# A Perceiver layer: the value projection's first step by heads, weights loaded ahead, the last store awaited later, and self-attention's first normalisation moved

### What does this kernel compute?

```python
x = x + xattn(layernorm(x), ctx)        # x 64x32x512, ctx 64x257x256, 16 heads of 128
#   q = rmsnorm(x @ Wq) * gq;  k = rmsnorm(ctx @ Wk) * gk;  v = ctx @ Wv
#   softmax(q k' / sqrt(128)) @ v, then @ Wo   (2048 -> 512)
x = x + attn(layernorm(x))              # 512 wide, 16 heads of 32, Wqkv, Wproj, bproj
#   attention runs over the 32 tokens of one batch entry
x = x + moe(layernorm(x))               # 8 experts, the best 2 of each token, hidden 352, SiLU
```

### What does the change do?

- `attend`: the final wait for the stores to `values_scratch` goes out; the queue of `project_values` does it before its own loads. Two pieces of Wo (1 MB each) are loaded during the last pair of entries.
- `project_values`, first step: the high and low halves of `u` are made head by head (four of each, a quarter of the size), and TensorE waits head by head.
- `project_values`, last block: VectorE takes the statistics of the first two tiles of `x_res` and normalises them, GpSimd makes the root, and the first piece of Wqkv is loaded, into buffers that outlive the stage (`first_norm`, `first_moments`, `first_piece`).
- `self_attend` starts with the transposes of that block; its own normalisation begins with block 1, its loads with piece 1. Semaphore counts follow.

```diff
--- before.py
+++ after.py
@@ -722,11 +722,12 @@
                             for c in range(CC):
                                 sp.dma_start(u_in[n][:, :, c, :], first_values[:, :, c, n * P:(n + 1) * P]
                                              ).then_inc(u_loaded, 16)
+                        for place, rows in wo_ahead:
+                            sp.dma_start(place, rows).then_inc(wo_loaded, 16)
                 by_pairs(sp, one, 2)
                 store(B // 2 - 1, 1)
-                for s in stored:
-                    sp.wait_ge(s, 16 * B // 2)
                 sp.wait_ge(u_loaded, 16 * 2 * CC)
+                sp.wait_ge(wo_loaded, 16 * len(wo_ahead))
 
             @block.tensor
@@ -1166,20 +1178,21 @@
             @block.sync
             def _(sp):
                 def load(i, n):
-                    if after(i, n, 2):
-                        sp.wait_ge(u_lo, HG * i + n - 1)
+                    if isinstance(i, int) and i == 0 and n == 2:
+                        sp.wait_ge(first_lo, 4)
+                    else:
+                        sp.wait_ge(u_lo, HG * i + n - 2)
                     for c in range(CC):
                         sp.dma_start(u_in[n % 2][:, :, c, :],
                                      in_blocks[i + n // HG, :, :, c, 4 * Q * (n % HG):4 * Q * (n % HG + 1)]
                                      ).then_inc(u_loaded[n % 2], 16)
 
                 def load_piece(k):
-                    if k >= 2:
-                        sp.wait_ge(w_lo, k - 1)
+                    sp.wait_ge(w_lo, k - 1)
                     sp.dma_start(raw_piece(k), wo_groups[k]).then_inc(piece_in[k % 2], 16)
 
-                for k in range(2):
-                    load_piece(k)
+                for s in values_stored:
+                    sp.wait_ge(s, 16 * B // 2)
 
                 def block_of(i):
@@ -1192,12 +1205,19 @@
                         if isinstance(i, int) and i == 0 and n + 2 < HG:
                             load_piece(n + 2)
                 each_block(sp, block_of)
+                sp.dma_start(first_piece[:, :, :],
+                             wqkv_t.rearrange("(c p) n -> p c n", p=P)[:, :, 0:first_piece.shape[2]]
+                             ).then_inc(piece_ahead, 16)
+                sp.wait_ge(piece_ahead, 16)
 
             @block.tensor
             def _(pe):
                 def through_wv(i, n):
-                    pe.wait_ge(u_lo, HG * i + n + 1)
+                    if after(i, n, 1):
+                        pe.wait_ge(u_lo, HG * i + n)
                     for h in range(4):
+                        if not after(i, n, 1):
+                            pe.wait_ge(first_lo, h + 1)
                         bank = ps_o[n % 2 * 2 + h // 2]
                         if h % 2 == 0 and after(i, n, 2):
@@ -1238,7 +1258,8 @@
             @block.scalar
             def _(act):
                 def piece_high(k):
-                    act.wait_ge(piece_in[k % 2], 16 * (k // 2 + 1))
+                    if k >= 2:
+                        act.wait_ge(piece_in[k % 2], 16 * (k // 2))
                     act.activation(half_of_piece(k, 0), raw_piece(k), ACT.Copy).then_inc(w_hi, 1)
 
@@ -1255,8 +1276,10 @@
                                        ps_o[n % 2 * 2 + j][:, :].rearrange("p (h w) -> p h w", h=2),
                                        ACT.Copy).then_inc(o_hi, 1)
 
-                for n in range(2):
-                    u_high(0, n)
+                for h in range(4):
+                    act.activation(u_hl[0][0][:, :, :, h * Q:(h + 1) * Q], u_in[0][:, :, :, h * Q:(h + 1) * Q],
+                                   ACT.Copy).then_inc(first_hi, 1)
+                u_high(0, 1)
 
@@ -1296,8 +1319,12 @@
                                           ps_y[t][:, :].unsqueeze(1), x_in[:, t:t + 1, :],
                                           ALU.add).then_inc(y_added, 1)
 
-                for n in range(2):
-                    u_low(0, n)
+                for h in range(4):
+                    part = slice(h * Q, (h + 1) * Q)
+                    dve.wait_ge(first_hi, h + 1)
+                    dve.tensor_tensor(u_hl[0][1][:, :, :, part], u_in[0][:, :, :, part],
+                                      u_hl[0][0][:, :, :, part].bitcast(F32), ALU.subtract).then_inc(first_lo, 1)
+                u_low(0, 1)
 
@@ -1309,11 +1336,32 @@
                             u_low(i, n + 2)
                         if n == 0 and after(i, n, 1):
                             add(i - 1)
+                        if isinstance(i, int) and i == LAST and n == 1:
+                            dve.wait_ge(y_added, T)
+                            for t in range(T):
+                                dve.bn_stats(stats[:, t, :], x_res[:, t, :]).then_inc(x_stats, 1)
+                            dve.wait_ge(x_stats, T)
+                            dve.memset(spare[:, :], 0.0)
+                            for t in range(T):
+                                dve.bn_aggr(first_moments[:, t, :], stats[:, t, :]).then_inc(x_moments, 1)
+                        if isinstance(i, int) and i == LAST and n == HG - 1:
+                            dve.wait_ge(x_root, 1)
+                            for t in range(T):
+                                dve.tensor_scalar(first_norm[:, t, :], x_res[:, t, :], first_moments[:, t, 0:1],
+                                                  x_var[:, t, 1:2], ALU.subtract, ALU.mult).then_inc(x_normed, 1)
                 each_block(dve, block_of)
                 add(LAST)
 
-
-def self_attend(nc, wqkv_t, x_res, mixed, ident, minus_half, eps):
+            @block.gpsimd
+            def _(pool):
+                pool.wait_ge(x_moments, T)
+                pool.tensor_tensor(x_var[:, :, 0], first_moments[:, :, 1], eps[:, 0:1].to_broadcast([P, T]),
+                                   ALU.add).then_inc(x_eps, 1)
+                pool.wait_ge(x_eps, 1)
+                pool.tensor_tensor(x_var[:, :, 1], x_var[:, :, 0], minus_half[:, 0:T], ALU.pow).then_inc(x_root, 1)
+
@@ -1341,7 +1389,7 @@
         stats = mem.sbuf("stats", [P, T, 6])
         moments = mem.sbuf("moments", [P, T, 2])
         x_var = mem.sbuf("x_var", [P, T, 2])
-        x_norm = mem.sbuf("x_norm", [P, T, M])
+        x_norm = first_norm
...
+        piece[0] = first_piece[:, :, :]
@@ -1414,7 +1463,7 @@
         with nc.Block() as block:
             @block.sync
             def _(sp):
-                for j in range(PIECES):
+                for j in range(1, PIECES):
                     if j >= RING:
                         sp.wait_ge(w_lo, j - RING + 1)
...
             def _(act):
                 def piece_high(j):
-                    act.wait_ge(piece_in[j % RING], 16 * (j // RING + 1))
+                    if j > 0:
+                        act.wait_ge(piece_in[j % RING], 16 * (j // RING + (j % RING > 0)))
...
                                   probs[:, :, :].rearrange("p h q -> p (h q)")).then_inc(probs_turned, 1)
 
-                norm_stats(0)
-                norm_apply(0)
                 piece_low(0)
                 x_low(0)
...
                         pool.wait_ge(own_by_pool, 2 * tile + b - 1)
 
-                root(0)
                 for o in own[0:2]:
                     pool.memset(o[:, :, :], 0.0).then_inc(own_zeroed, 1)
@@ -2550,20 +2596,30 @@
         eps = mem.sbuf("eps", [P, 1])
         logits = mem.sbuf("logits", [P, TILES, E])
         shared_constants(nc, ident, minus_half, eps)
+        values_stored = [mem.sem(f"values_stored{i}") for i in range(2)]
         queries(nc, a["x"], a["wq"], a["wk_t"], a["gq"], a["gk"], scores_scratch, ident, minus_half, eps)
...
                 wv_hl = ahead.pair("wv", [P, C // P, a["wv"].shape[1]])
                 u_in = [ahead.sbuf(f"u_in{i}", [P, 8, C // P, P]) for i in range(2)]
+                wo_groups = a["wo"].rearrange("(g h d) m -> g d h m", h=4, d=P)
+                wo_places = [x_res[:, TILES - 4 * (i + 1):TILES - 4 * i, :] for i in range(2)]
                 attend(nc, a["ctx_t"], a["ctx_rows"], a["ctx_last"], last_parts, a["last_t"], a["wk"],
-                       scores_scratch, values_scratch, a["wv"], wv_hl, u_in,
+                       scores_scratch, values_scratch, a["wv"], wv_hl, u_in, list(zip(wo_places, wo_groups)), values_stored,
                        x_res[:, :, :].rearrange("p t m -> p (t m)"), ident, minus_half, eps)
-                project_values(nc, a["x"], a["wo"], values_scratch, wv_hl, u_in, x_res)
+                first_mem = Memory(nc, first, "first")
+                first_norm = first_mem.sbuf("norm", [P, 2, M], side="right")
+                first_moments = first_mem.sbuf("moments", [P, 2, 2], side="right")
+                first_piece = first_mem.sbuf("piece", [P, M // P, 2 * P], side="right")
+                project_values(nc, a["x"], a["wo"], a["wqkv_t"], wo_groups, wo_places, values_scratch, values_stored,
+                               wv_hl, u_in, x_res, first_norm, first_moments, first_piece, minus_half, eps)
```

(48 more changed lines are left out.)

### What did one profiled run look like?

How to read it: one execution, slowest core, us unless ns; L and a number is a source line. 1 busy time by engine, 2 the same in 40 slices (tenths; PEclk the granted TensorE clock), 3 DMA queues, 4 the chain that set the end, 5 groups by cost and what they waited for, 6 DMA issues and landing times. The chain is left out here.

```text
span 2472.9 us, 43627 instructions
## 1 busy us (share of the span) xinstructions
PE 2317.6 (94%) x13811; PEld 1994.1 (81%) x13811; DVE 1546.6 (63%) x3993; ACT 1156.7 (47%) x2266; POOL 1118.0 (45%) x961
## 2 busy tenths in 40 slices
PE   6999969999999999999999999889998997858997
PEld 5888858888888888888888888678887886647986
DVE  6555555666666666666666666654444766575674
ACT  4333334555555555555555555543332443214664
POOL 3444435665666666666666666400001111124775
PEclk9999989999999999999999999989998999878999
DMA  4434341222222222222222222375451000644665
GB/s 151 122 119 121 117 155 61 91 77 77 90 90 77 77 90 90 77 77 90 90 77 77 90 90 77 120 218 138 129 152 60 1 1 1 209 153 81 112 115 85
DMA packets 212745, 242.68 MB, mean 98 GB/s; under 512 B 11200, under 2 KB 162752, under 8 KB 211392
## 3 DMA queue, kind: packets, MB, share of 16 engines
q1 hardware_dynamic: 202368, 217.59, 28.0%
q0 software_dynamic: 10304, 24.12, 5.7%
HBM read 153.39 MB, written 88.28 MB: 98 GB/s over the span
## 5 line engine op out<-in xcount | busy, mean ns | idle before, releaser
L907 DVE TENSOR_REDUCE a_k_ms<-a_k_sq 128x4 f32<-128x512 f32 x512 | 344.3, 683 | 137.9 <-ACT a_k_sq L837 136.3
L837 ACT ACTIVATE a_k_sq<-a_ps_keys 128x512 f32<-128x512 f32 x516 | 307.7, 596 | 255.9 <-PE a_ps_keys L23 208.2
L21 PE MATMUL a_ps_keys<-a_wk_hi,a_ctx_t_hi 128*128 128x512 f32 x1024 | 411.5, 402 | 5.8 <-ACT a_k_sq L837 5.8
L23 PE MATMUL a_ps_keys<-a_wk_hi,a_ctx_t_lo 128*128 128x512 f32 x1024 | 405.7, 396 | 0.0
L22 PE MATMUL a_ps_keys<-a_wk_lo,a_ctx_t_hi 128*128 128x512 f32 x1024 | 403.9, 394 | 0.0
L1064 POOL TENSOR_TENSOR a_k_rstd<-a_k_var,all_minus_half 128x16 f32<-128x16 f32 x128 | 372.0, 2906 | 10.4
L1043 POOL TENSOR_TENSOR a_q_lo<-a_q_in,a_q_hi 128x1024 fp32r<-128x1024 f32 x64 | 161.2, 2519 | 258.8 <-DVE a_q_hi L951 258.8
L21 PEld LDWEIGHTS a_ps_keys<-a_wk_hi,a_ctx_t_hi 128*128 128x128 f32 x1024 | 192.9, 188 | 47.2 <-issue 6.2
L23 PEld LDWEIGHTS a_ps_keys<-a_wk_hi,a_ctx_t_lo 128*128 128x128 f32 x1024 | 192.7, 188 | 46.4
L22 PEld LDWEIGHTS a_ps_keys<-a_wk_lo,a_ctx_t_hi 128*128 128x128 f32 x1024 | 194.1, 190 | 40.3
L849 ACT ACTIVATE kept_x_res<-a_ps_turn 128x512 f32<-128x512 f32 x128 | 74.9, 585 | 238.2 <-PE a_ps_turn L810 238.2
(11 more groups left out here) (308 smaller groups left out, 6632.5 us busy)
## 6 DMA issues: line engine op xcount, KB each, us to landing
scores_scratch<-q_staged SPq DMA_DIRECT2D x64, 512.0 KB, 4.1
a_q_in<-scores_scratch SPq DMA_DIRECT2D x64, 512.0 KB, 3.4
values_scratch<-kept_x_res SPq DMA_DIRECT2D x64, 512.0 KB, 3.0
ahead_u_in<-values_scratch SPq DMA_DIRECT2D x64, 512.0 KB, 5.2
a_ctx_t_in<-in_ctx_t SPq DMA_DIRECT2D x64, 258.0 KB, 3.5
a_rows_in<-in_ctx_rows SPq DMA_DIRECT2D x64, 256.0 KB, 3.2
all_raw<-in_experts SPq DMA_DIRECT2D x8, 1473.5 KB
q_x_in<-in_x SPq DMA_DIRECT2D x8, 512.0 KB, 5.6
```

What stands on the lines that cost most here:

```text
L21: pe.matmul(out, left_hi, right_hi, start=first, stop=False)
L23: return pe.matmul(out, left_lo, right_hi, start=False, stop=last)
L837: act.activation(k_sq[place][:, :], ps_keys[place][:, :], ACT.Square, scale=float(P) ** -0.5).then_inc(keys_squared, 1)
L907: dve.tensor_reduce(out, k_sq[place][:, :].rearrange("p (h d) -> p h d", h=4), AX_X, ALU.add).then_inc(keys_summed, 1)
```

### How long did it take before?

| what | value |
|---|---|
| median of 3 runs | 2478.09 us |
| profiled execution: time, span | 2474.6, 2472.9 us |
| TensorE busy over the span | 94% |
| VectorE, ScalarE, GpSimd busy | 63%, 47%, 45% |
| `project_values` | 1608 to 1888 us of the span |
| TensorE busy 1604 to 1640 us, mean granted clock | 25.27 us, 0.81 |
| TensorE busy 1640 to 1680 us, mean granted clock | 37.90 us, 1.00 |
| TensorE busy 1780 to 1885 us, mean granted clock | 105.00 us, 1.00 |
| TensorE busy 1885 to 1930 us, mean granted clock | 34.25 us, 0.81 |
| DMA 1604 to 1640 us: share, rate | 0.83, 248 GB/s |
| ScalarE's waits for a transfer of `u_in`, end and length | 1631.48 (6.59), 1640.57 (4.40) |
| first piece of Wqkv: high half from, takes; low half takes | 1892.84, 1.06; 1.21 us |
| end of the last addition to `x_res` | 1888.34 us |

### What was predicted before the run?

TensorE, run dry at two hand-overs and busy between them, only has to start earlier: 5.7 us at the first plus 5.8 us at the second make 11.5 us less, giving 2466 us, range 2461.5 to 2471.

### Did it help?

The edit hardly moved the run time (-0.40%).

The changed kernel takes 2466.72 us (median of 9 runs, 2464.55 to 2472.47) against 2477.05 us before (9 runs): 10.3 us less, ratio 0.9960, 95% interval 0.9951 to 0.9970. Busy times hardly move: TensorE 2316.5 us against 2317.6.

What follows compares the result with a forecast made beforehand.

Steps and rivals of the forecast that it cites:

- Second hand-over: Into self-attention: transposes start near 1889.1 and the first product near 1892.7 instead of 1898.55, 5.8 us gained.
- up to 2.6 us if the clock did not fall: Second hand-over: if TensorE's 6.3 us idle shrinks enough to keep the granted clock from falling, up to 2.6 us more.
- The 1 us that the forecast let this clearing take back: Second hand-over: GpSimd's clearing of two tiles beside VectorE's first steps may take 1 us back.
- First hand-over: From attention into the value projection: later store wait 2.7 us plus splitting the first step 3.0 us, sum 5.7 us.
- The late wait: First hand-over: with the last store awaited later, the stage starts near 1605.7 instead of 1608.39, 2.7 us gained.
- the price of the barrier: First hand-over: it needs only the 0.7 us or so that the other hand-over takes.
- Splitting by heads: Value projection's first step: by quarters TensorE waits about 1.3 us instead of 4.3, 3.0 us gained.
- its strongest danger: TensorE, restarted in short bursts behind quarters, stays at half clock after both hand-overs; costs more than both sums, about 2481 us.
- the shift of the chain: First hand-over: first low half of the output weights moves by about 5.6 us, and two transfers ScalarE awaits move with it.
- Weights loaded ahead: First hand-over: the two transfers move earlier also because 2 MB of weights no longer travel in this stretch; no separate size.

### Why the total was right and its first part was not

**Main cause.** The change makes the kernel 10.3 us faster (2477.05 to 2466.72) because TensorE, the busiest engine, stands still for less time at two hand-overs between stages. The larger share is the second, into self-attention: with its first block normalised and its first weights loaded during the stage before, the first product starts 5.1 us instead of 10.9 us after the last addition to x. That part alone took 2470.96 us against 2476.84, 5.9 us less. The part at the first hand-over alone took 2473.56 us, 3.3 us less. They add to 9.2 of the 10.3 us, within the interval of the whole change (7.4 to 12.1 us).

**Second hand-over: forecast 5.8 us, plus up to 2.6 us if the clock did not fall. The 5.8 us came, and the clock fell.** The shift of the first product is 5.8 us (10.90 - 5.13). The first matmul of the product took 0.55 us in the traces of both kernels: half clock. It was back sooner, though: the granted clock was 1.00 from 1895 on, where before it was 0.66 from 1900 to 1905. What that gives on top is small. Before and after, the first scores differ by 7.4 us (36.02 and 28.64 us after the last addition), but the trace of the kernel before has one more half-clock stretch right ahead of the scores, and other kernels with the same hand-over lack it. Traces of the same kind compared, the new hand-over is 6.0 to 6.4 us shorter, 0.2 to 0.6 us beyond the product's shift. That the half clock costs time here was shown with the kernel before and throwaway transposes in the gap: granted clock 1.00, the product started 0.2 us sooner, and the scores came 1.9 to 2.2 us earlier; the forecast had put up to 2.6 us on it. The time of that kernel, 2474.90 against 2476.48 us, has an interval that includes no change at all.

The normalisation cost nothing where it was put, in VectorE's gaps of the last block: with this part alone the way from the end of block 0 to the last addition took 239.09 us, and 239.08 before. The same step on two tiles took 1.00 us there, against 4.13 at the start of self-attention, where GpSimd clears tiles for 3.83 us of that time. The Trainium skill, page "Perfetto Trace Analysis", section "Optimizing Scalar/DVE Operations", says that VectorE and GpSimd share a port of SBUF which some VectorE operations hold as a lock; the trace agrees as far as the step took four times as long beside GpSimd's clearing, but no run took the clearing away. The 1 us that the forecast let this clearing take back from the gain is not seen: the product's shift is the full 5.8 us.

**First hand-over: forecast 5.7 us, got 2.7.** The forecast added 2.7 us from awaiting the last store later and 3.0 us from splitting the first step, and let both stand until the end. Positions here are counted from the start of attention's last copy. The missing 3.0 us went in four places.

- The late wait was to start the stage 2.7 us earlier, with the 0.7 us of the other hand-over as the price of the barrier. The stage starts at 2.66 instead of 4.53 us: 1.9 us. About 0.45 of the missing 0.8 us come with the weights loaded ahead: without them the stage starts at 2.21 us. For the rest the price of this barrier is higher than that of the other one; why was not tried.
- Splitting by heads was to give 3.0 us. TensorE begins 1.41 instead of 4.28 us after the stage's first copy: 2.9 us. This term was right. The Trainium skill, same page and section, advises breaking up instructions where an engine that isn't saturated causes bubbles on another, and the trace agrees.
- So TensorE started 4.7 us earlier, but the first low half of the output weights ended only 4.1 us earlier, and block 0 only 4.0. The forecast named TensorE at half clock behind the quarters as its strongest danger, and a small part of that came: from TensorE's first matmul to ScalarE's copy of its second result it took 5.53 us instead of 4.92, and in 1 us stretches the clock is back at 1.00 about 5.4 us after that matmul instead of 4.0. In one execution with the quarters where TensorE was at full clock when the stage began, it took 4.66 us.
- The step that failed most was to let the shift of the chain stand until the end. The prediction did not look at the place where block 0 ends and TensorE waits for the fourth low half of the weights. There TensorE comes early by more than the weights do, the gap grows from 2.10 to 3.56 us, the clock falls to half (0.79 over the next 8 us, where it was 1.00), and 1.3 us are given back. With 24 throwaway transposes in the gap the clock stayed at 1.00, and the way from there to the last addition took 239.07 us instead of 240.38.

**Weights loaded ahead: said to help "also", and in truth needed.** Without them the changed kernel took 2471.72 us, 5.1 us less than the kernel before instead of 10.3 us less. Of the 5.2 us that are gone the trace puts 2.9 us on the first hand-over: its last addition comes 284.0 us after attention's last copy, as in the kernel before (283.8). The transfer of u for step 2 (counted from 0) then queues behind 2 MB of weights, ScalarE waits 3.62 us for it, and what follows in its order slips, so that block 0 ends only 1.4 us earlier than before the change, after a gap of 6.35 us. The half clock behind that gap takes the rest: 240.69 us from there to the last addition instead of 239.08. I expected at most 1 us from this and was wrong. The other 2.3 us are not explained by the traces. Loaded ahead and nothing else changed, the weights give nothing either (2476.42 against 2476.48 us): with the late start ScalarE had waited only 0.22 us for that transfer, and the first low half of the weights, on which the next loads hang, ends 18.7 us after the last copy instead of 18.4. Early start and early load pay only together. Which of the late wait and the split needs the early load was not tried.

**The total.** 2466 was forecast, 11.5 us less than 2478.09, and 2466.72 came, 10.3 us less than 2477.05. Three things met: 3.0 us too much at the first hand-over; 0.2 to 0.6 us at the second that the 5.8 left out; and a start that more runs put 1.0 us lower. By the traces the two hand-overs give 8.7 to 9.1 us, and the rest lies within the interval of the time. So the total was right in part by luck.

### What carries over to other kernels?

When a stage is made to start earlier, follow the shift to the next place where the same engine waits: if what it waits for moves less, the gap there grows, and a longer gap can cost the clock on top. An earlier start and an earlier load can be worth nothing singly and something together; try the pair and each half before one is dropped. Work that hangs only on the first results of a stage is best done inside that stage, in the gaps of an engine that isn't the bottleneck, rather than after the barrier. And before a difference between two traces is put down to a change, look whether one of them has a half-clock stretch that other traces of the same code lack: here one was worth 1.1 to 1.4 us, as much as some of the effects.

### What did the runs show of the hardware?

- At the end of block 0 TensorE kept the full clock across waits of 2.10 to 2.38 us and fell to 1.2 GHz across 3.56, 3.62 and 6.35 us; refilled with throwaway work, it kept it. The Trainium skill, page "Perfetto Trace Analysis", section "Matmul Optimizations", says that the engine "dynamically scales power based on utilization"; the trace agrees, and work that nobody uses counts.
- The length of a wait alone does not decide. At the earlier wait of the same stage, for the first low half of the weights, the clock fell behind waits of 2.01 to 2.05 us in the four kernels where TensorE starts late (0.64 to 0.72 from 1624 to 1628 us), and stayed at 1.00 behind 1.99 and 2.01 us in two where it starts early. Ahead of the first scores waits of 2.05 us were followed by the half clock in one trace and not in two others.
- The hand-over after attention took 0.4 us longer in each kernel with the weights loaded ahead: stage start 2.66 us after the last copy against 2.21 without them, and 4.92 against 4.53 with the store awaited as before. They add a semaphore and a wait that is met early (the share of DMA is 0.00 from 1600 to 1604 us in the changed kernel); which of the two costs the time was not tried.
- The scatter of what lies outside the change (attention's first copy at 406.8 to 409.2 us) is as large as the first hand-over's gain, so positions have to be taken from a mark close by.
